# Plain float32 products in place of split products, patch copies moved between engines, and three transpose slots

**Profile.** One profiled execution on the slowest core, in us unless ns is written; L12 is line 12 of the kernel. 1 busy time (PEld: TensorE's weight loads), 2 busy tenths in 40 slices (PEclk: granted clock), 3 DMA queues, 4 the chain that ended last, 5 costly groups with the idle time before them and its releaser, 6 DMA issues.

```text
span 1672.1 us, 31550 instructions
## 1 busy us (share of the span) xinstructions
PE 1520.6 (91%) x9964; PEld 1425.8 (85%) x9964; DVE 1174.8 (70%) x2406; ACT 1021.7 (61%) x2326; POOL 738.5 (44%) x891
## 2 busy tenths in 40 slices
PE   5199999999999999969999999999667777999998
PEld 4099999999999999968999999999666666888886
DVE  2368998989999999877777777777111115888887
ACT  0088887777777778766666666666000004777776
POOL 0012333232333332288666666664000005999996
PEclk9599999999999999979999999999899998999999
DMA  5854444444444444246655655654899997999996
GB/s 160 257 188 150 183 183 183 183 172 158 157 155 157 157 167 157 78 138 204 191 181 179 192 184 178 192 187 161 215 229 232 231 227 210 309 310 305 318 311 210
DMA packets 178491, 331.86 MB, mean 198 GB/s; under 512 B 12938, under 2 KB 83566, under 8 KB 176465
## 3 DMA queue, kind: packets, MB, share of 16 engines
q1 hardware_dynamic: 177617, 329.06, 62.2%
q10 hardware_dynamic: 768, 1.48, 0.4%
HBM read 223.17 MB, written 106.63 MB: 197 GB/s over the span
## 4 chain that ended last, share of the span: by engine, by line
PE 80%; DMA 12%; SPq 3%; DVE 2%; POOL 2%; issue 1%; ACT 1%; POOLq 0%; DVEq 0%; ACTq 0%
PE psum L1319 22%; PE psum L1295 17%; PE psum L1283 10%; PE psum L1298 10%; DMA src<-x_proj 9%; PE psum L1432 9%; PE psum L1448 4%; PE psum L1420 3%; PE psum L1336 2%; DMA band<-zeros 1%; PE psum L1384 1%; PE psum L1385 1%; POOL xn L685 1%; SPq L414 1%; SPq L383 1%
## 5 line engine op out<-in xcount | busy, mean ns | idle before, releaser
L1295 PE MATMUL psum<-wf_parts,xT_hi 128*128 128x388 f32 x1568 | 326.6, 350 | 0.8 <-ACT xT_hi L778 0.8
L685 POOL TENSOR_SCALAR xn<-hin 128x192 f32<-128x192 f32 x200 | 238.0, 1201 | 129.6 <-DMA hin<-h_tokens 129.3
L1295 PEld LDWEIGHTS psum<-wf_parts,xT_hi 128*128 128x128 f32 x1568 | 268.1, 190 | 1.2 <-ACT xT_hi L778 1.2
L1005 DVE TENSOR_TENSOR xT_lo<-psum,xT_hi 128x1024 fp32r<-128x1024 f32 x196 | 237.8, 1213 | 33.6 <-ACT xT_hi L778 33.5
L1283 PE MATMUL psum<-ident,patch 128*128 128x128 f32 x1568 | 205.6, 275 | 37.0 <-DVE patch L374 37.0
L778 ACT ACTIVATE xT_hi<-psum 128x1024 fp32r<-128x1024 f32 x196 | 200.9, 1025 | 57.5 <-PE psum L1283 57.5
L1283 PEld LDWEIGHTS psum<-ident,patch 128*128 128x128 f32 x1568 | 171.0, 141 | 39.6 <-issue 37.3
L1298 PE MATMUL psum<-wf_parts,xT_lo 128*128 128x194 f32 x1568 | 203.9, 272 | 0.0
L1298 PEld LDWEIGHTS psum<-wf_parts,xT_lo 128*128 128x128 f32 x1568 | 203.7, 192 | 0.0
L718 POOL TENSOR_TENSOR gy<-gy,Y 128x768 f32<-128x768 f32 x50 | 90.5, 1812 | 210.7 <-DVE coef L1168 210.2
L1432 PE MATMUL psum<-w_out_sb,sh 128*128 128x224 f32 (+1 forms) x800 | 167.9, 355 | 0.1
(11 more groups left out here) (163 smaller groups left out, 3404.5 us busy)
## 6 DMA issues: line engine op xcount, KB each, us to landing
band<-in_x SPq DMA_DIRECT2D x12, 6048.0 KB, 22.1
toep<-padded_filter SPq DMA_DIRECT2D x48, 540.8 KB
gates<-gate SPq DMA_DIRECT2D x50, 448.0 KB, 2.5
gy<-gates SPq DMA_DIRECT2D x50, 448.0 KB, 4.8
hin<-h_tokens SPq DMA_DIRECT2D x50, 390.0 KB, 3.9
hb<-h_tokens SPq DMA_DIRECT2D x50, 390.0 KB, 5.0
x_proj<-proj SPq DMA_DIRECT2D x100, 192.0 KB, 2.1
h_tokens<-htile SPq DMA_DIRECT2D x14, 1365.0 KB, 5.9
```

Of the source, the lines that this page charges most:

```text
L685: ins = nc.gpsimd.tensor_scalar(xn[s][:, q, 0:DIM], hin[s][:, q, 0:DIM], hin[s][:, q, DIM:DIM + 1], hin[s][:, q, DIM + 1:DIM + 2], ALU.sub ...
L1005: nc.vector.tensor_tensor(xT_lo[ww % 2][:, :, :].rearrange("p c b -> p (c b)"), ps[:, k:k + 2, :].rearrange("p k b -> p (k b)"), xT_hi[ww ...
L1295: nc.tensor.matmul(o, hi[:, c, :], wf_parts[:, c, :], start=(c == 0), stop=False)
```

**Timings so far.**

| what | value |
|---|---|
| median time (3 runs) | 1661.51 us |
| profiled execution: its own time / its span | 1673.97 us / 1672.1 us |
| mean granted TensorE clock | 0.973 of full speed |
| PE busy | 1520.6 us (91%) |
| DVE, ACT, POOL busy | 1174.8 us (70%), 1021.7 us (61%), 738.5 us (44%) |
| chain that ended last, by engine | PE 80%, DMA 12%, SyncE queue 3%, DVE 2%, POOL 2% |
| the same by line | L1319 22%, L1295 17%, L1283 10%, L1298 10% |
| patch copy L374 from 300 to 700 us, mean of one | DVE 797 ns (x81), ACT 1011 ns (x18), POOL 1151 ns (x27) |
| idle time of PE before L1283, L1295, L1298 from 300 to 700 us | 0.0 us each |

**Task.**

```python
# tokens: 16x16 patches of 128 images 224x224x3, each image beside its four one-pixel shifts
x5 = jnp.concatenate([x] + _shifts(x), axis=-1)
tokens = _patchify(x5, PATCH)                       # (128, 196, 3840)
ln = (tokens - mu) * jax.lax.rsqrt(var + EPS) * gamma + beta
h = jnp.einsum('bnf,fd->bnd', ln, W) + b            # (128, 196, 192)
h = jnp.concatenate([cls_tok, h], axis=1)           # 197 tokens
# mixer
xn = _layernorm(h)
x_short = depthwise_conv1d(xn, w_short, 1) + b_short
x_proj, z_proj, v1, v2 = jnp.split(xn @ w_in + b_in, 4, axis=-1)
y = depthwise_conv1d(x_proj, filt, L // 2) * v1 * v2 * silu(z_proj)
h = h + (y + x_short) @ w_out + b_out
# tree of 21 nodes: logits, ten steps down, gelu, weights_out
h = h + fff(_layernorm(h), weights_in, weights_out)
```

**Patch.** The token products and the input projection take plain float32 operands. The high and low parts, their copies, subtractions and sums, and the splitting of the weights are gone: 8 products of 193 columns in each turn, 2 products in each stack, with the bias as a row of ones in the second. Patch copies go to GpSimd (12 of 14) and ScalarE (2 of 14), over 5 patch slots; VectorE makes none. Each transposed patch is copied out of PSUM in halves, one by ScalarE and one by VectorE, over three slots, and the products run two turns behind the transposes. The scratch of the squares moves from PSUM to SBUF.

```diff
-COPY_POOL = (4, 8, 13)
-COPY_ACT = (6, 11)
+COPY_ACT = (4, 8)
+COPY_POOL = tuple(w for w in range(GRID) if w not in COPY_ACT)
+NPATCH, NTURN = 5, 3
-WCOL = DIM + 2
+WCOL = DIM + 1
-KTOK = (128, 128, 128, 128, PART[1] + NBIAS)
 KMIX = (128, PART[1] + 1)
+XCOL = DIM + 32
...
@@ ScalarE, stage 1
+                    act_e.wait_ge(xT_in_psum, 2 * n + 1)
+                    if n >= NTURN:
+                        act_e.wait_ge(tok_in_psum, n - NTURN + 1)
+                    nc.scalar.activation(xT[n % NTURN][:, 0:NCHUNK // 2, :].rearrange("p c b -> p (c b)"),
+                                         ps[:, 2 * (n % NTURN), :], ACT.Copy).then_inc(xT_act_ready, 1)
...
-            def copy_token(n, s, ww, hh, first):
-                nc.scalar.activation(praw[s][:, ww, :], ps[:, 4 + ww % 2, WCOL:2 * WCOL], ACT.Copy).then_inc(tok_copied, 1)
...
-            nc.scalar.activation(wa_hi[:, :], win[:, 0, :], ACT.Copy).then_inc(win_his, 1)
-            nc.scalar.activation(win_bh[:, :], win_b[:, :], ACT.Copy).then_inc(win_his, 1)
-            nc.scalar.activation(wb_hi[:, :], win[:, 1, :], ACT.Copy).then_inc(win_his, 1)
@@ VectorE, stage 1
-            own(nc.vector.tensor_copy(wf_hi, wf[:, :, :]))
-            own(nc.vector.tensor_tensor(wf_lo, wf[:, :, :], wf_hi.bitcast(F32), ALU.subtract))
...
-                    nc.vector.tensor_tensor(xT_lo[ww % 2][:, :, :].rearrange("p c b -> p (c b)"),
-                                            ps[:, k:k + 2, :].rearrange("p k b -> p (k b)"),
-                                            xT_hi[ww % 2][:, :, :].rearrange("p c b -> p (c b)").bitcast(F32),
-                                            ALU.subtract).then_inc(xT_lo_ready, 1)
+                    nc.vector.tensor_copy(xT[n % NTURN][:, NCHUNK // 2:, :].rearrange("p c b -> p (c b)"),
+                                          ps[:, 2 * (n % NTURN) + 1, :]).then_inc(xT_dve_ready, 1)
+                    if n >= 2:
+                        keep_token(n - 2)
...
@@ TensorE, stage 1
+                for k in range(2):
+                    if n >= NTURN:
+                        pe.wait_ge((xT_act_ready, xT_dve_ready)[k], n - NTURN + 1)
+                    for c in range(NCHUNK // 2):
+                        at = 128 * (NCHUNK // 2 * k + c)
+                        last = nc.tensor.transpose(ps[:, 2 * (n % NTURN) + k, 128 * c:128 * c + 128],
+                                                   patch[n % NPATCH][:, at:at + 128], ident[:, :])
+                    last.then_inc(xT_in_psum, 1)
...
-                for c in range(NCHUNK):
-                    nc.tensor.matmul(o, hi[:, c, :], wf_parts[:, c, :], start=(c == 0), stop=False)
-                pe.wait_ge(xT_lo_ready, n + 1)
-                for c in range(NCHUNK):
-                    last = nc.tensor.matmul(o[:, 0:WCOL], lo[:, c, :], wf_hi[:, c, :], start=False, stop=(c == NCHUNK - 1))
+                    if c == NCHUNK // 2:
+                        pe.wait_ge(xT_dve_ready, n + 1)
+                    last = nc.tensor.matmul(ps[:, 6 + n % 2, 0:WCOL], xT[n % NTURN][:, c, :], wf[:, c, :],
+                                            start=(c == 0), stop=(c == NCHUNK - 1))
                 last.then_inc(tok_in_psum, 1)
...
-                    if not (first and ww == 0):
-                        products(n - 1, (ww - 1) % GRID, first)
+                    if n >= 2:
+                        products(n - 2)
@@ TensorE, stage 2
             def stacked(o, lhs, rhs):
-                for k in range(len(KTOK)):
-                    last = nc.tensor.matmul(o, lhs(k), rhs(k), start=(k == 0), stop=(k == len(KTOK) - 1))
+                for k in range(2):
+                    last = nc.tensor.matmul(o, lhs(k), rhs(k), start=(k == 0), stop=(k == 1))
             def weights(c0, c1):
-                rows = (wa_hi, wa_lo, wa_hi, wb_hi, wb_lo)
-                return lambda k: rows[k][0:KTOK[k], c0:c1]
+                return lambda k: win[0:KMIX[k], k, c0:c1]
...
                     def tok(q0, q1):
-                        return lambda k: rows[k][0:KTOK[k], 128 * q0:128 * q1]
+                        return lambda k: xnT[p][0:KMIX[k], k, 2 + q0:2 + q1, :].rearrange("p l b -> p (l b)")
```

More of the change, by code:

```diff
@@ L44 @@
 NCHUNK = 8
-COPY_POOL = (4, 8, 13)
-COPY_ACT = (6, 11)
-OWN_DVE = [w for w in range(GRID) if w not in COPY_POOL + COPY_ACT]
+COPY_ACT = (4, 8)
+COPY_POOL = tuple(w for w in range(GRID) if w not in COPY_ACT)
+NPATCH, NTURN = 5, 3
 EDGE_OPS = 6
-PATCH_SLOT = [2 if w in COPY_POOL else (w - sum(v < w for v in COPY_POOL)) % 2 for w in range(GRID)]
-WCOL = DIM + 2
+WCOL = DIM + 1
 KROW = NFEAT // 128
@@ L132, in build @@
     band = [r1.take(f"band{s}", [128, BAND, PITCH]) for s in range(2)]
[L133 to L136, removed]
+    wf = r1.take("wf", [128, NCHUNK, WCOL])
+    wf_end = r1.at
+    xT = [r1.take(f"xT{s}", [128, NCHUNK, 128]) for s in range(NTURN)]
     praw = [r1.take(f"praw{s}", [128, GRID, WCOL]) for s in range(2)]
@@ L139, in build @@
     prep_end = r1.at
-    patch = [r1.take(f"patch{s}", [128, NCHUNK * 128]) for s in range(3)]
+    patch = [r1.take(f"patch{s}", [128, NCHUNK * 128]) for s in range(NPATCH)]
+    squared = r1.take("squared", [128, PATCH, PXF])
     sq_rows = r1.take("sq_rows", [128, 2, 2, ROWF])
@@ L160, in build @@
     w_sc = pr.take("w_scaled", [128, KROW, DIM])
-    pr2 = Region(big + 8 * BAND * PITCH + 8 * NCHUNK * WCOL)
+    pr2 = Region(wf_end)
     w_sh = pr2.take("w_shown", [128, NSHIFT, NCHUNK, DIM])
-    wf = pr2.take("wf", [128, NCHUNK, WCOL])
     gam = pr2.take("gam", [128, KROW])
@@ L181, in build @@
     NWIN = 3 * DIM + DIMN
[L182 to L185, removed]
+    win = r2.take("win", [128, 2, NWIN])
+    hin = [r2.take(f"hin{s}", [128, QUAD, HCOL]) for s in range(2)]
+    xn = [r2.take(f"xn{s}", [128, QUAD, XCOL]) for s in range(2)]
+    assert r2.at <= big + 4 * BAND * PITCH
     xnT = [r2.take(f"xnT{s}", [128, 2, QUAD + 2, 128]) for s in range(2)]
[L187 to L198, removed]
     silu = [r2.take(f"silu{p}", [128, 2, DIM]) for p in range(2)]
@@ L366, in lay_out @@
     def lay_out(eng, n, s, ww):
[L368 to L371, removed]
+        slot = n % NPATCH
+        if n >= NPATCH:
+            eng.wait_ge(xT_in_psum, 2 * (n - NPATCH) + 2)
         at = LEAD - CH + PXF * ww
@@ L470, in left_band @@
             def left_band(hh):
-                hold(sp, patch_dve, len(OWN_DVE) * (hh - 1))
                 hold(sp, patch_act, len(COPY_ACT) * (hh - 1))
@@ L480, in _ @@
                 load_band(hh, hh % 2, 0, BAND)
-                store_h(hh - 2, hh % 2)
+                if hh >= 3:
+                    store_h(hh - 3, (hh - 3) % 2)
             for hh in (GRID - 2, GRID - 1):
@@ L492, in _ @@
                     load_band(hh, s, 0, BAND)
-                store_h(hh - 2, s)
+                store_h(hh - 3, 1 - s)
             sp.wait_ge(pads_stored, 48)
@@ L501, in _ @@
             sp.dma_start(win[:, 0, 0:4 * DIM], w_in[0:128, :]).then_inc(win_loaded, 16)
[L502 to L505, removed]
+            sp.dma_start(win[0:PART[1], 1, 0:4 * DIM], w_in[128:DIM, :]).then_inc(win_loaded, 16)
+            sp.dma_start(win[PART[1]:PART[1] + 1, 1, 0:4 * DIM], rep(b_in, 1)).then_inc(win_loaded, 16)
             def load_hin(i, s):
                 sp.dma_start(hin[s][:, :, :], h_scr[:, bass.ds(QUAD * i, QUAD), :]).then_inc(hin_loaded[s], 16)
+            store_h(GRID - 3, (GRID - 3) % 2)
             sp.wait_ge(h_stored[0], 16)
@@ L643, in _ @@
             nc.gpsimd.memset(band[1][:, :, LEAD + ROWF:PITCH], 0.0)
-            for s in range(3):
+            for s in range(NPATCH):
                 nc.gpsimd.memset(patch[s][:, PATF:], 0.0)
@@ L659, in rsqrt_h, with edge_difs @@
                     .then_inc(hstat_ready, 1)
-            def tile(hh, s, turn, first, last):
[L662 to L673, removed]
+            def edge_difs(hh, part):
+                if part == 0:
+                    pool.wait_ge(edge_squared, EDGE_OPS * hh + 4)
+                    nc.gpsimd.tensor_tensor(rows_in, rows_in, rows_out, ALU.subtract).then_inc(edge_dif, 1)
+                else:
+                    pool.wait_ge(edge_squared, EDGE_OPS * hh + 6)
+                    nc.gpsimd.tensor_tensor(sq_cols[:, :, :, 0:CH], sq_cols[:, :, :, 0:CH], sq_cols[:, :, :, CH:],
+                                            ALU.subtract).then_inc(edge_dif, 1)
+            def tile(hh, s, turn, first, last):
+                pool.wait_ge(left_loaded if first else band_loaded[s], 16 * (turn + 1))
+                for ww in range(GRID):
+                    if first and ww == GRID // 2:
+                        pool.wait_ge(band_loaded[s], 16)
+                    if ww in COPY_POOL:
+                        lay_out(nc.gpsimd, GRID * hh + ww, s, ww).then_inc(patch_pool, 1)
+                    if ww == 3 and hh >= 1:
+                        rsqrt_tokens(hh - 1, 1 - s)
+                    if ww == 6 and hh >= 2:
+                        rsqrt_h(hh - 2, s)
```

(139 more changed lines are left out.)

49 lines of the change are left out of this document (16 added, 33 removed).

**Effect.** New time over old: 1.1415, so slower.

The changed kernel takes 1892.43 us, the median of 4 runs (1885.28 to 1907.69), against 1658.12 us for the kernel before (median of 4, 1653.17 to 1668.87). The ratio is 1.1415, with a 95% interval of 1.1322 to 1.1508: slower by 234 us.

The account below looks back on a forecast made before the run. TensorE was taken to bound both changed stages, so only its own work counts. From 1661.5 us, +62 us for stage 1, +170 us for stage 2 and -8 us for weight splits gave 1886 us, between 1855 and 1925.

Parts of the forecast that it names:

- The price of a plain product: Read in stage 4: 380 ns for 224 columns, 645 ns for 384; 1.66 ns a column and about 8 ns more.
- Stage 1: Token products: eight cost 2.64 us in place of 2.36 us; a turn gains 0.28 to 0.36 us, +55 to +70 us.
- Stage 2: Input projection: a batch takes 12.4 us in place of 9.03 us, times 50 is +170 us.
- The saving from the weight splits: At the heads of stages 1 and 2: two weight splits go, an estimated -8 us.
- GpSimd's copies: Stage 1: 12 copies of 1.15 us a band, 14 us in a band of 48 us, should not hold TensorE up.
- The way to no loss: Both stages: plain products at the split ones' pace per column would give about 1150 us; faster was given 2%.

**Why the prediction was right.**

The forecast was 1886 us, between 1855 and 1925, slower with a chance of 97%. Measured were 1892.43 us.

**The main cause.** TensorE was the limit of both changed stages, and a plain float32 product costs it 1.68 to 1.70 ns a column, where a float32r product of 388 columns took 186 ns, 0.48 ns a column. The change replaces 16 products in a turn by 8, and 50 in a batch by 20, but one plain product costs more than the float32r products that it stands for: 329 ns against 186 + 109 = 295 ns in stage 1, and two plain products of 384 columns 1.29 us against 0.88 us for the five before in stage 2. With the format of the token products alone set to float32r in the changed kernel, all else kept, the time fell from 1892.43 to 1648.12 us. That shows the format as the cause in stage 1; in stage 2 no run changed the format alone, and there it rests on TensorE's rows, which are full before and after and whose growth of 3.61 us a batch lies in the products (3.53 us) and the transposes (0.08 us). The Trainium skill, in the page FP8 and Floating Point Precision, section TensorE Precision Notes, gives four passes through the array for true float32. This case's trace agrees, though it shows no pass by itself (each plain product leaves two records): from 224 to 384 columns a plain product grows from 380 to 645 ns, 1.66 ns or four cycles of 2.4 GHz a column, and from 384 to 512 columns a float32r product grows from 176 to 231 ns, 0.43 ns or about one cycle.

**The price of a plain product, taken from stage 4.** The prediction read 380 ns for 224 columns and 645 ns for 384 from stage 4 of the kernel before and carried them over to 193 and 512 columns as 330 and 857 ns. Measured were 2.63 us / 8 = 329 ns and 3.44 us / 4 = 860 ns. So the price carried over to another stage, to other widths, and to stationary operands of 96 columns, where stage 4's had 128.

**Stage 1.** A turn was to grow by 0.28 to 0.36 us, +55 to +70 us in all. With the change made in stage 1 alone the kernel took 1719.23 us, 61 us more than before, and in the profiled execution of the changed kernel the stage with its hand-over to the next grew by 59.9 us. The forecast's turn of 3.15 us was one turn; the mean was 3.18 us, so the growth to 3.50 us is 0.32 us, or 63 us in 196 turns. The first turns give about 3 us back. In the kernel before, the first 24 transposes and 16 products, with a wait of 0.77 us among them, took 9.5 us, 4.8 us more than at the later pace, at a granted clock of 0.50 (1.2 GHz) from 81 to 86 us and 0.64 from 86 to 91 us. In the changed kernel TensorE ran its first 24 transposes without a wait in 4.1 us, 1.5 us more than at the later pace, and had the full 2.4 GHz from 86 us on.

**Stage 2.** A batch was to grow from 9.03 to 12.4 us, +170 us. It grew from 8.92 to 12.53 us, which is 181 us in 50 batches, and in the profiled execution the stage grew by 177.7 us. This term was mis-sized by about 8 us: 9.03 us came from a window of 340 us whose last 4 us lay behind the last product of the stage, and the new batch was put 0.1 us too short (11.66 us of products for the forecast 11.6 us, 0.87 us of transposes for 0.8 us). With the change made there alone the kernel took 1828.7 us, 171 us more than before, with a 95% interval of 157 to 184 us, which does not tell 170 from 178.

**The saving from the weight splits.** An estimated 8 us were to go with the splits at the heads of the two stages. None of it reached the end. At the head of stage 1 the splits did stand in TensorE's way: two steps of VectorE, 76.98 to 79.76 us, ahead of the first patch copy. With them gone the first patch copy had to wait for its DMA instead, until 81.22 us, and the first transposes started at 82.36 us, for 81.01 us before; in the six profiled executions they started between 78.9 and 82.4 us. At the head of stage 2 the splits had run beside other work, from 711.55 to 715.41 us, while TensorE waited for GpSimd: 11.0 us before and 11.4 us after. From the last token product to the first projection product TensorE's pause was about 18 us in both kernels. This step of the prediction failed: it counted work as time without a row that shows TensorE waiting for it and for nothing else.

**What was luck.** Both errors pointed the same way. With the growth as traced, 60 and 178 us, and nothing for the splits the sum would have been 1661.5 + 60 + 178 = 1899 us, and the 1892.43 us measured lie between that and the forecast. Stages 3 and 4, which did not change, took 460 to 486 us from one profiled execution to the next, so that the forecast came within 7 us is in part luck. That it came within its range, 35 us to either side, is not.

**GpSimd's copies.** They were not to hold TensorE up. With them put back on VectorE the kernel took 1900.2 us, 8 us more, which is within the spread of the runs, and part of it is a wait of 4.85 us for the third patch at the start of the stage; inside it the turn stayed at 3.50 us. And with the faster float32r products the same copies carried turns of 2.30 us, of which they were then one of the limits (18 us of waiting in 200 us).

**The way to no loss.** If plain products had kept the pace of split ones, the kernel would have come to about 1150 us. No row shows such a pace for plain operands; in all four stages of the changed kernel a column costs the same 1.68 to 1.70 ns at the full clock. And 1150 us took TensorE alone as the limit: with one-part float32r token products the turn was 2.30 us on average and not 1.8 us, since VectorE and GpSimd held it up, which by an estimate (196 x 0.5 us) makes it about 1250 us.

**What to carry to other kernels.**

Where TensorE is full, count its time by what each product costs in its format, not by the number of products: a product put together from float32r parts can be cheaper than the plain float32 product, here 2.36 us against 2.63 us a turn and 8.1 us (8.92 us less 0.79 us of transposes) against 11.7 us a batch. A neighbouring stage of the same kernel often shows the price already, if blocks are read from start to start; it held here to 1%. A mean over a window holds only if the window ends inside the stage: 4 us too many made a batch of 8.92 us into one of 9.03 us. Work taken off engines that TensorE does not wait for gave nothing: VectorE and ScalarE lost 442 us of busy time together, and neither changed stage got shorter.

**What the runs showed of the hardware.**

VectorE's step that scales and shifts the token (htile from praw and tok_bias, two large inputs in SBUF) was much slower in places, 703 ns on average from 300 to 700 us, against 421 ns before. The timeline of the changed kernel shows where:

```profile
299.39 3.05 POOL L646 TENSOR_TENSOR sq_rows<-sq_rows 128x1344 f32<-128x1344 f32 x1 [5.01 <-ACT sq_rows L786]
299.68 4.05 DVE L1014 SCALAR_TENSOR_TENSOR htile<-praw,trstd,tok_bias 128x192 f32<-128x192 f32 x2
302.38 2.21 POOL L357 COPY patch<-band 128x972 f32<-128x972 f32 x2
304.84 0.40 DVE L1014 SCALAR_TENSOR_TENSOR htile<-praw,trstd,tok_bias 128x192 f32<-128x192 f32 x1
```

Two of these steps, the first of which began 0.3 us behind GpSimd's subtraction of 3.05 us, took 4.05 us together, where one takes 0.40 us a little later. The first of the two took 2.98 us of it and the second, beside a patch copy of GpSimd, 1.15 us. With the patch copies on VectorE the same pair took 3.31 us beside the same subtraction, 2.98 and 0.41 us:

```profile
303.91 3.05 POOL L646 TENSOR_TENSOR sq_rows<-sq_rows 128x1344 f32<-128x1344 f32 x1 [9.72 <-ACT sq_rows L784]
304.20 3.31 DVE L1021 SCALAR_TENSOR_TENSOR htile<-praw,trstd,tok_bias 128x192 f32<-128x192 f32 x2
309.20 0.40 DVE L1021 SCALAR_TENSOR_TENSOR htile<-praw,trstd,tok_bias 128x192 f32<-128x192 f32 x1
```

The same executions show the step with and without the overlap. Of the 115 steps from 300 to 700 us in the changed kernel, 49 met no instruction of GpSimd and took 0.40 to 0.41 us each; 8 began inside the subtraction, 2.8 us before its end, and took 2.97 to 2.98 us; 17 began inside a patch copy, 0.6 to 0.9 us before its end, and took 0.84 to 1.15 us. Each of the slow ones ended 0.2 us behind the instruction of GpSimd that it had begun in. But 16 began inside GpSimd's power of 14 elements in each partition (htile<-hvar,half_neg, 2.63 us), 1.6 to 2.0 us before its end, and took 0.41 us: that one held nothing up. In the kernel before the steps began in the subtraction only at its very end, 9 times, and took 0.56 to 0.58 us.

The Trainium skill, in the page SBUF — State Buffer, section Who interferes with whom, says that a VectorE instruction with two inputs in SBUF contends with a GpSimd instruction that reads SBUF. The traces agree for the subtraction and the copies, and not for the power, which reads SBUF too; there the measurement decides.

It cost nothing in these kernels, since VectorE was far from the limit. In the run with float32r token products, where VectorE was busy 191.68 of 200 us, the 88 steps took 843 ns on average. At 0.41 us each they would have taken 38 us less of VectorE's time (an estimate). Whether the turn would have become shorter was not tried.
